# Third attention: weight centring and inverse roots moved to GpSimd, and a new order of its keys, queries and stacks between the chunks

## What was changed

- Centring: VectorE keeps the three sums over groups; the scaling and subtraction go to GpSimd, and the split of the bias rows into three bfloat16 parts goes to GpSimd (differences) and ScalarE (copies).
- Inverse roots: the square root on ScalarE and the reciprocal on VectorE go. VectorE makes a first guess from the bits of the variance, and GpSimd refines it in three Newton steps, twelve operations for each of the six names.
- Order: among the chunks the queries come after chunk 2 instead of 3, the keys of batch 3 after chunk 4 instead of 5, the stacks after chunks 2, 4, 5 and the last instead of 1, 4, 6 and the last; the first query stack gets a room of its own and follows the last key stack at once; all four downs of the second half stand among the scores. The small table difference ("lutd") is made earlier on VectorE.

The core of the diff (GpSimd, ScalarE, VectorE, TensorE in this order; renamed counters are left out):

```diff
         def copied(k):
 
...
+            def center(i):
+
+                v, mean = CENTERED[i]
+                wide = [v.shape[0], v.shape[1], HD2] if len(v.shape) == 3 else [v.shape[0], v.shape[1], v.shape[2], HD2]
+                pool.wait_ge(w2_sum, i + 1)
+                link(pool.tensor_scalar(mean, mean, 1.0 / HD2, None, ALU.mult))
+                pool.tensor_tensor(v, v, mean.unsqueeze(len(wide) - 1).to_broadcast(wide), ALU.subtract).then_inc(
+                    bias_step if i == 2 else w2_ready, 1)
+
+            def bias_rest(n):
+
+                pool.wait_ge(bias_step, 2 * n)
+                pool.tensor_tensor(bias_rows, bias_rows, bias3, ALU.subtract).then_inc(bias_step, 1)
+
+            def inverse_root(name):
+
+                lo, n = (4, TPH) if name[0] == "q" else (0, 2)
+                half, root, part = m2[:, lo:lo + n, :], r2[:, lo:lo + n, :], r2[:, lo + n:lo + 2 * n, :]
+                pool.wait_ge(seed2, norm2(name))
+                for i in range(3):
+                    link(pool.tensor_tensor(part, root, root, ALU.mult))
+                    link(pool.tensor_tensor(part, part, half, ALU.mult))
+                    link(pool.tensor_scalar(part, part, -1.0, 1.5, ALU.mult, ALU.add))
+                    last = pool.tensor_tensor(root, root, part, ALU.mult)
+                    if i < 2:
+                        link(last)
+                last.then_inc(root2, 1)
+
+            in_units(4)
+            hidden(4)
+            center(0)
+            in_units(5)
+            hidden(5)
+            center(1)
+            in_units(6)
+            hidden(6)
+            center(2)
+            in_units(7)
+            bias_rest(1)
+            hidden(7)
+            bias_rest(2)
+            ln_pow(6, 0)
+            ln_pow(6, 1)
+            ln_pow(7, 0)
+            inverse_root("k0")
+            ln_pow(7, 1)
             ln_pow(8)
+            for name in ("k1", "k2", "q0", "k3"):
+                inverse_root(name)
...
-            def deviations(name):
-
-                lo, n = (4, TPH) if name[0] == "q" else (0, 2)
-                act.wait_ge(var2, norm2(name))
-                act.activation(r2[:, lo:lo + n, :], m2[:, lo:lo + n, :], ACT.Sqrt, scale=1.0 / HD2, bias=qk_eps[:, 0:1]).then_inc(dev2, 1)
+
+            def bias_high():
+
+                act.wait_ge(bias_step, 1)
+                act.copy(bias3, bias_rows).then_inc(bias_step, 1)
+
+            def bias_mid():
+
+                act.wait_ge(bias_step, 3)
+                act.copy(bias3[32:64], bias_rows[32:64])
+                act.copy(bias3[64:96], bias_rows[64:96]).then_inc(bias_step, 1)
+
+            def bias_low():
+
+                act.wait_ge(bias_step, 5)
+                act.copy(bias3[64:96], bias_rows[64:96]).then_inc(w2_ready, 1)
@@ -1110,7 +1178,14 @@
                 elif c == 5:
                     silu_pair(TPH + 3)
                     hidden_out(TPH + 2)
+                    bias_high()
+                elif c == 2:
+                    act.wait_ge(ld_2, LD2)
+                    act.copy(pick.rearrange("p a m -> p (a m)"), pick_rows).then_inc(w2_ready, 1)
+                elif c == 6:
+                    bias_mid()
             hidden_out(NT - 1)
+            bias_low()
             ln_apply(6, 0)
             ln_out(6, 0)
             squares("k0")
@@ -1119,7 +1194,6 @@
             values_out(0)
             ln_apply(7, 0)
             ln_out(7, 0)
-            deviations("k0")
             ln_apply(7, 1)
             ln_out(7, 1)
@@ -1147,38 +1221,34 @@
                 return v.unsqueeze(2).to_broadcast([P, 2 * H2, n, HD2])
 
             silu(0, 1, 0)
+            ln_apply(8)
             squares("k1")
             values_out(1)
             silu(0, 1, 1)
+            ln_out(8)
+            silu(0, 1, 2)
             stack_even(0)
-            ln_apply(8)
-            deviations("k1")
-            silu(0, 1, 2)
-            ln_out(8)
             keys_high(1)
             keys_mid(1)
+            squares("k2")
+            values_out(2)
+            squares("q0")
             silu(0, 1, 3)
-            squares("k2")
-            squares("q0")
-            values_out(2)
             silu(0, 1, 4)
-            deviations("k2")
-            deviations("q0")
+            squares("k3")
+            values_out(3)
             stack_even(1)
+            keys_high(2)
+            keys_mid(2)
             silu(0, 1, 5)
-            keys_high(2)
-            squares("k3")
-            keys_mid(2)
-            values_out(3)
+            stack_even(2)
+            stack_high(0)
+            keys_high(3)
             silu(0, 1, 6)
-            deviations("k3")
-            stack_even(2)
-            keys_high(3)
+            stack_mid(0)
+            keys_mid(3)
             silu(0, 1, 7)
-            keys_mid(3)
-            stack_high(0)
             stack_even(3)
-            stack_mid(0)
             stack_even(B)
...
-            def center(v, mean):
-
-                wide = [v.shape[0], v.shape[1], HD2] if len(v.shape) == 3 else [v.shape[0], v.shape[1], v.shape[2], HD2]
-                link(dve.tensor_reduce(mean, v, AX.X, ALU.add))
-                link(dve.tensor_scalar(mean, mean, 1.0 / HD2, None, ALU.mult))
-                return dve.tensor_tensor(v, v, mean.unsqueeze(len(wide) - 1).to_broadcast(wide), ALU.subtract)
...
 
                 lo, n, v = (4, TPH, qs[int(name[1])]) if name[0] == "q" else (0, 2, k_sq)
                 dve.wait_ge(sq2, norm2(name))
-                dve.tensor_reduce(m2[:, lo:lo + n, :], v, AX.X, ALU.add).then_inc(var2, 1)
+                half, root = m2[:, lo:lo + n, :], r2[:, lo:lo + n, :].bitcast(I32)
+                link(dve.tensor_reduce(half, v, AX.X, ALU.add))
+                link(dve.tensor_scalar(half, half, 0.5 / HD2, 0.5 * QK_EPS, ALU.mult, ALU.add))
+                link(dve.tensor_scalar(root, half.bitcast(I32), 1, None, ALU.logical_shift_right))
+                dve.tensor_scalar(root, root, -1.0, ROOT_SEED, ALU.mult, ALU.add).then_inc(seed2, 1)
 
             def normed(name):
 
                 b = int(name[1])
                 lo, n, v = (4, TPH, qf[b % 2]) if name[0] == "q" else (0, 2, kf)
                 r, flat_r = r2[:, lo:lo + n, :], r2[:, lo:lo + n, :].rearrange("p t h -> p (t h)")
-                dve.wait_ge(dev2, norm2(name))
-                link(dve.reciprocal(r, r))
+                dve.wait_ge(root2, norm2(name))
+                if name[0] == "k":
             gate(0, 0, 2)
             ffn0_round(4)
+            group_sums(*CENTERED[0])
             gate(0, 0, 3)
-            center_weights(0)
             ffn0_gated(5)
+            group_sums(*CENTERED[1])
+            group_sums(*CENTERED[2])
             gate(0, 0, 4)
             ffn0_round(5)
-            center_weights(1)
             ffn0_add(4)
             ffn0_gated(6)
             gate(0, 0, 5)
             ffn0_round(6)
-            center_weights(2)
             ffn0_add(5)
-            center_weights(3)
             ffn0_gated(7)
             layer_norm_stats(6, 0)
             gate(0, 0, 6)
+            dve.wait_ge(ld_i2, 16 * 5)
+            lp = lut[:, :].rearrange("p (k two) -> p k two", two=2)
+            dve.tensor_tensor(lutd[:, :], lp[:, :, 1], lp[:, :, 0], ALU.subtract)
 
             gate(0, 1, 0)
             variances("k1")
-            stack_odd(0)
             gate(0, 1, 1)
             normed("k1")
+            gate(0, 1, 2)
+            stack_odd(0)
             keys_rest(1)
-            gate(0, 1, 2)
             keys_low(1)
-            gate(0, 1, 3)
             variances("k2")
             variances("q0")
+            gate(0, 1, 3)
+            normed("k2")
             gate(0, 1, 4)
-            normed("k2")
             normed("q0")
+            variances("k3")
             stack_odd(1)
             keys_rest(2)
+            keys_low(2)
             gate(0, 1, 5)
-            variances("k3")
-            keys_low(2)
+            stack_odd(2)
+            normed("k3")
+            stack_rest(0)
+            keys_rest(3)
             gate(0, 1, 6)
-            normed("k3")
-            stack_odd(2)
-            keys_rest(3)
+            stack_low(0)
+            keys_low(3)
             gate(0, 1, 7)
-            keys_low(3)
-            ffn_add(0, 1, 0)
-            stack_rest(0)
             stack_odd(3)
-            stack_low(0)
             stack_odd(B)
             for h in range(H2):
                 maxima(0, h)
                 if h % HPB == HPB - 1 and h < H2 - 1:
-                    ffn_add(0, 1, h // HPB + 1)
+                    ffn_add(0, 1, h // HPB)
             maxima_parts(0)
             stack_rest(1)
+            ffn_add(0, 1, TPH - 1)
...
                 if c == 0:
                     keys_values(1)
                 elif c == 1:
+                    ln_transpose(8)
+                elif c == 2:
+                    pe.wait_ge(xnT_done, xnT_count(8))
                     stack_keys(0)
-                elif c == 2:
```

(117 more changed lines are left out.)

4 lines of the change are left out of this document (2 added, 2 removed).

## What the kernel has to compute

```python
def _ln(t, w, b):                      # per head of 16 columns
    m = jnp.mean(t, axis=-1, keepdims=True)
    v = jnp.var(t, axis=-1, keepdims=True)
    return (t - m) * jax.lax.rsqrt(v + EPS) * w + b      # EPS = 1e-6

def _attn(q, k, v):
    s = jnp.einsum('bhqd,bhkd->bhqk', q, k) * SCALE
    p = jax.nn.softmax(s, axis=-1)
    return jnp.einsum('bhqk,bhkd->bhqd', p, v)

# feed-forward layer ahead of it (L1): hidden size 256, inner size 1024
gate, up, down = x @ w_gate.T, x @ w_up.T, (silu(gate) * up) @ w_down.T
```

## The kernel as it stood

| | before |
| --- | --- |
| time, median of 3 runs (range) | 992.24 us (991.56 to 992.71) |
| the profiled execution: time / span | 989.88 us / 988.1 us |
| granted TensorE clock, mean of the span | 0.955 |
| busy, share of the span: TensorE / VectorE / ScalarE / GpSimd | 871.6 us, 88% / 653.4, 66% / 546.9, 55% / 366.3, 37% |
| 500 to 556 us (first half of L1 layer): TensorE busy, granted clock | 43.51 of 56.00 us, 0.88 |
| 556 to 579 us | 23.00 of 23.00 us, 1.00 |
| 579 to 611 us (chunks of the second half) | 24.10 of 32.00 us, 0.90 |
| 611 to 641 us (chunks, and stacks) | 24.14 of 30.00 us, 0.88 |
| 641 to 665 us (first scores and downs) | 18.17 of 24.00 us, 0.88 |
| 665 to 988 us (the rest) | 293.83 of 323.00 us, 0.97 |

### Profiler output for the unedited kernel

The page is one execution under the profiler, slowest core; times in us unless marked ns, Lnnn a source line. Parts: engine busy times, 40 slices in busy tenths (PEclk is TensorE's granted clock), DMA queues, the critical chain, the costliest instruction groups (busy, mean ns, idle before and its releaser), DMA issues.

```text
span 988.1 us, 13238 instructions
## 1 busy us (share of the span) xinstructions
PE 871.6 (88%) x4462; PEld 615.1 (62%) x4466; DVE 653.4 (66%) x1237; ACT 546.9 (55%) x1026; POOL 366.3 (37%) x257
## 2 busy tenths in 40 slices
PE   4797799999999999987887997779788899999998
PEld 3355587777777787754433754468677775554646
DVE  4337789899999989787766344475898862353211
ACT  2477577777778777975331564627677761112110
POOL 1211577787877778648342310021000000600000
PEclk8899799999999999999997998889899999899999
DMA  4003000000100000110210200000000003000000
GB/s 131 17 0 144 17 17 16 16 16 16 32 16 16 16 19 1 49 43 1 77 35 1 86 1 0 1 1 2 1 1 2 1 1 136 1 0 1 17 5 22
DMA packets 12572, 24.00 MB, mean 24 GB/s; under 512 B 4376, under 2 KB 8208, under 8 KB 11376
## 3 DMA queue, kind: packets, MB, share of 16 engines
q1 hardware_dynamic: 12096, 20.27, 6.4%
q10 hardware_dynamic: 432, 3.15, 0.8%
HBM read 22.37 MB, written 1.05 MB: 24 GB/s over the span
## 4 chain that ended last, share of the span: by engine, by line
PE 39%; DVE 11%; ACT 4%; issue 3%; POOL 1%; DMA 0%; ACTq 0%; DVEq 0%
PE PS L2488 16%; PE PS L2500 7%; PE PS L2675 3%; DVE max_groups L1891 2%; PE PS L2405 1%; PE PS L2275 1%; PE PS L2009 1%; PE PS L2348 1%; PE PS L2659 1%; PE PS L2440 1%; PE PS L2422 1%; PE PS L2660 1%; ACT regB L1077 1%; ACT regC L1197 1%; DVE regB L1937 1%
## 5 line engine op out<-in xcount | busy, mean ns | idle before, releaser
L583 POOL TENSOR_TENSOR X<-X,xn 128x512 f32<-128x512 f32 x62 | 103.5, 1669 | 68.8 <-ACT xn L829 68.0
L542 POOL TENSOR_SCALAR veps<-mv 128x4 f32<-128x4 f32 (+1 forms) x20 | 5.8, 292 | 298.8 <-DVE mv L1270 293.6
L1354 DVE TENSOR_SCALAR_CACHE_REDUCE regA<-PS,nrq 128x256 bf16<-128x256 f32 x128 | 56.0, 474 | 37.8 <-PE PS L2084 36.0
L1377 DVE TENSOR_TENSOR_SCAN regB<-regB 128x1024 f32<-128x1024 f32 x30 | 78.6, 2620 | 1.2 <-POOL regA L662 1.0
L576 POOL TENSOR_TENSOR y<-y,regB 128x1024 f32<-128x1024 f32 x32 | 75.5, 2362 | 9.4 <-DVE regB L1388 9.3
L853 ACT ACTIVATE regA<-PS,nb,rq 128x256 f32<-128x256 f32 x128 | 72.0, 575 | 11.7 <-DVE regA L1354 10.9
L2675 PE MATMUL PS<-regA 128*128 128x128 f32 x512 | 71.3, 284 | 4.0 <-ACT regA L1210 3.9
L2106 PE MATMUL PS<-regA 128*128 128x256 f32 x256 | 67.0, 384 | 7.3 <-DVE qss L1341 7.3
L2488 PE MATMUL PS<-xnT,regB 128*128 128x512 f32 x128 | 64.3, 650 | 8.9 <-DVE regA L1551 7.6
L2675 PEld LDWEIGHTS PS<-regA 128*128 128x128 f32 x512 | 64.5, 197 | 7.5 <-ACT regA L1210 6.5
L2084 PE MATMUL PS<-regA 128*128 128x256 f32 x256 | 67.8, 388 | 0.0
(11 more groups left out here) (310 smaller groups left out, 2084.5 us busy)
## 6 DMA issues: line engine op xcount, KB each, us to landing
regA<-in_W SPq DMA_DIRECT2D x16, 384.0 KB, 3.1
regB<-in_wg SPq DMA_DIRECT2D x2, 1024.0 KB, 6.3
regB<-in_wu SPq DMA_DIRECT2D x2, 1024.0 KB, 7.8
X<-in_x SPq DMA_DIRECT2D x1, 1024.0 KB, 8.9
regC<-in_wg ACTq DMA_DIRECT2D x1, 1024.0 KB, 6.0
regC<-in_wu ACTq DMA_DIRECT2D x1, 1024.0 KB, 8.0
regC<-in_wd ACTq DMA_DIRECT2D x1, 1024.0 KB, 11.1
regB<-in_wd SPq DMA_DIRECT2D x1, 1024.0 KB, 4.7
```

The source lines that it names most:

```text
L583: pool.tensor_tensor(xt, xt, part, ALU.add).then_inc(x0_add, 1)
L1354: ins = dve.tensor_scalar(spill[:, i, q, :], bank(S_BANK + i)[:, q * S:(q + 1) * S], nrq[par][:, t:t + 1], None, ALU.mult, ALU.min, accum_ ...
L1377: dve.tensor_tensor_scan(v(hs), v(decays), v(dBu), 0.0, ALU.mult, ALU.add).then_inc(scan_done, 1)
```

## Expected

TensorE was taken to set the time, its idle time before and after 556 to 579 us being winnable. First half 7, chunks 6 and scores 3 us sum to 16 us: 992 less 16 gives 976 us, range 967 to 985 us.

## Measured

The edit saved 2.3% of the run time.

The changed kernel takes 970.32 us (median; 967.66 to 970.81) against 992.48 us for the kernel before: a ratio of 0.9769, 95% interval 0.9746 to 0.9792, or 22 us won. The profiled execution took 970.81 us, with a span of 969.0 us.

A forecast was written before the change was run, and what follows sets the result against it.

The forecast's parts named there:

- First half of the L1 layer: VectorE relieved of centring and bias split: 6 us waiting and 3 us slow clock won, less 2 us; about 7 us.
- Chunks: Second half's chunks: queries a chunk earlier, against waits of 6.78 and 2.41 us; net 6 us won.
- Third key stack: Chunks of the second half: coming only one chunk after the second stack, it should wait some 2 us.
- Scores: Last down fills the 3.89 us wait for the maxima, second query stack finishes later in the loop; net 3 us.
- Roots: Chunks of the second half: the square roots and their table loads go; no separate size given.
- Queries: Chunks of the second half: queries a chunk earlier leave room for the Newton steps; no separate size given.
- The way to a slower kernel that was named: Newton chains on the path, 4 us each, GpSimd traffic delaying VectorE: some 24 us lost, near 997 us; slower 0.05.

## Review

### Why the prediction was right, and where it was small

The forecast was 976 us by 16 us of gain; 970.32 us was measured, 22 us of gain, inside the range of 967 to 985 us. The direction and the places were right. Stretches of time are compared below between points that TensorE passes in both traces: the first half of the L1 layer, the chunks of its second half, the first scores, and the attention loop over the first batch.

The main cause is the new order of the work among the chunks, on TensorE and on the engines that feed it: with the old order put back alone, the kernel took 983.71 us, 13.4 us more. The second cause is VectorE's relief of the centring and the bias split: with these put back alone it took 979.93 us, 9.6 us more. Where the inverse roots are taken made no difference that was measured (970.89 us with the square roots put back alone), nor did the place of the downs (970.55 us, with a scatter that could hide some 4 us). Which of the other moves of the new order carries its gain was not put to the test.

- First half of the L1 layer, forecast 7 us: 6 us of waiting and 3 us of slow clock won, 2 us given back by bias work on GpSimd ahead of a LayerNorm root. The stretch went from 61.94 to 51.30 us, 10.6 us won: 6.3 us of waiting, from which 1.16 us at the LayerNorm transposes is already taken, and 4.4 us of clock. So each of the three terms was a little off, and all to the same side: the two waits were 7.0 us, the two slow sets stood 4.45 us above two fast ones of 3.60 us in the prediction's own rows, and less was given back. With the work back on VectorE, waits of 1.59 and 5.40 us returned exactly; with only the two weight blocks back, the first alone, and 2.4 us. So the long bias chain is the larger part, about 6.4 us.
- Chunks, forecast 6 us: this term was mis-sized most, with 11.5 us won. The waits were summed well: 15.22 us before and 8.89 us after, 6.3 us won. But the slow clock behind the waits, which was counted in the first half, was left out here: TensorE's products in this stretch, without the down that moved, took 57.35 us before and 52.17 us after, at a granted clock of 0.89 and 1.00. That is 5.2 us more. Not all of it is sure to come: with the two weight blocks put back, at the same order, TensorE's products in chunks and scores took 72.41 instead of 69.66 us, and the two stretches 1.6 us more.
- Third key stack, forecast to wait some 2 us: 1.17 us.
- Scores, forecast 3 us, after what the later second query stack takes back in the loop. The wait for the maxima fell from 3.89 to 0.43 us. With the downs put back, chunks and scores lose 2.5 us and the loop wins 1.8 us, so filling that wait with a down is worth 0.7 us by the traces. The sign of both was right, and the term was too large.
- Roots, forecast to save the chunks' square roots and table loads: they save 2.9 us there and cost 2.7 us in the attention loop, where VectorE waits 1.85 us for GpSimd's twelve operations on the second query half, with the maxima of the next batch behind it. This loss was not foreseen. With the old chain, of a square root between two table loads of 1.28 us on ScalarE, VectorE had other work in the meantime and did not wait.
- Queries, forecast to have room for the Newton steps: they had, by 0.2 us. VectorE's first scaling of the queries ended at 596.90 us, and TensorE came to the transposes that wait for it at 597.11 us.
- The way to a slower kernel that was named, Newton chains of 4 us each on the path, came true only where the order leaves no room: a chain takes 3.8 us on 32 columns (549.66 to 553.46 us) and 5.6 us for the second query half. With the old order put back, chunks and scores took 97.03 us with the Newton chains and 95.07 us in the kernel before; in the new order the transposes that wait for the queries start without idle time.

The misses partly cancel, and that is luck: first half and chunks gave 3.6 and 5.5 us more than forecast, while scores and loop together, forecast to win 3 us, came out at 0.6 us lost (4.6 us won in the scores, counting the down that moved there, and 5.2 us lost in the loop).

The 13.4 and 9.6 us add up to 23 us, near the 22 us measured. By the ratios to the kernel before, each taken beside it, the parts are 14 and 13 us, with intervals of some 3 and 5 us, so the sum proves little. The stretches tell more: with the centring back, chunks and scores took 79.11 us against 78.98 us, and with the order back, the first half took 51.30 us as in the changed kernel. The two parts hardly touch.

The Trainium skill, in "Perfetto Trace Analysis", section "Optimizing Scalar/DVE Operations", says that moving work between GpSimd and VectorE might not help, since they share a read port. Here moving it to GpSimd and ScalarE helped by 9.6 us: GpSimd had been busy for 18.14 us of the first half's 61.94 us, while VectorE's order was on TensorE's path; the measurement decides.

### What to carry to other kernels

Where one engine is nearly always busy, first ask how early its program asks for each input, and how much other work stands between an input's making and its use. A new order of queries, key stacks and downs was worth about 13 us, and other arithmetic for the same inputs made no difference that was measured. A wait of some microseconds on TensorE is to be counted with the slow clock that may follow it: in both stretches that added 4 to 5 us to 6 us of waiting, though the same waits did not bring it every time. And a long chain of dependent operations costs time where the engine that waits for its end has urgent work behind that wait: the same Newton steps saved 2.9 us among the chunks and cost 2.7 us in the loop.

### What the runs showed of the hardware

A tiny VectorE operation can take as long as what is left of a GpSimd operation. The table difference on 128x8 elements took 2.60 us before the change. Timelines of GpSimd and VectorE, kernel before:

```profile
642.22 7.02 POOL L719 TENSOR_TENSOR regC<-regC 96x4096 bf16<-96x4096 f32 x1 [54.56 <-DVE regB L1854]
...
646.66 2.60 DVE L1921 TENSOR_TENSOR lutd<-lut 128x8 f32<-128x8 f32 x1
```

And in the changed kernel:

```profile
567.00 1.04 POOL L561 TENSOR_TENSOR rstd<-veps,neghalf 128x4 f32<-128x4 f32 x1
...
567.18 0.16 DVE L1909 TENSOR_TENSOR lutd<-lut 128x8 f32<-128x8 f32 x1
```

VectorE's operation that takes 2.60 us ends at 649.26 us, and GpSimd's of 7.02 us at 649.24 us. The Trainium skill, in "SBUF — State Buffer", section "SBUF: two separate sides", calls the port pair that the two engines share "an exclusive lock, not a bandwidth split", which the one that starts first holds for its whole instruction, also against a VectorE operation with two SBUF inputs; for VectorE's operation of 2.60 us the trace agrees. For the one beside a short GpSimd operation it does not: GpSimd's power on 128x4 elements had begun at 567.00 us and ran for 1.04 us, and VectorE's operation took 0.16 us in the middle of it (the profile's page calls GpSimd's spans rough).

The centring paid for this before the change. Timelines of GpSimd and VectorE, kernel before:

```profile
514.78 1.91 POOL L662 TENSOR_TENSOR regA<-regA,mx_s 128x1024 bf16<-128x1024 fp8e4 x1 [1.20 <-DVE regA L1523]
...
515.26 1.46 DVE L1627 TENSOR_SCALAR m<-m 128x32 f32<-128x32 f32 x1
```

The scaling of 32 columns took 1.46 us here and 0.18 us for the first weight block (at 507.42 us); it ended at 516.72 us, when GpSimd's operation ended at 516.69 us. For the bias rows the same step took 1.26 us and ended so too (528.47 and 528.44 us). That is some 2.4 us of the centring's time on VectorE.

The Newton chains did not slow VectorE so: the scaling of keys on VectorE took 0.69 us beside them, as before. But VectorE slowed the chains. For the second query half, three steps took 0.70, 0.74 and 0.69 us, where the same operations take 0.29 and 0.32 us in the rest of the chain, and each ended 0.12 to 0.15 us after a VectorE copy that had begun before it (670.75 us with 0.74 us, behind the copy from 670.59 to 671.35 us). These 1.2 us are part of the 1.85 us that VectorE then waits for the chain.

The granted clock of TensorE came back whole in a stretch that still has waits: 1.00 through all of 511 to 641 us in the changed kernel, with fifteen waits of at most 1.77 us, where it was 0.89 in the first half and the chunks before, with waits of 5.40 and 6.78 us. Behind those, TensorE's products ran for a while near the lower of its two levels: the transposes behind the wait of 6.78 us took 1.94 us, against 1.06 us without a wait, between the full clock of 2.4 GHz and half of it.

The length of a wait alone doesn't decide it. Behind a wait of 1.59 us the same eight products took 5.40 us in the kernel before, and 3.70 us with the centring put back or only its two weight blocks. Behind waits of 1.77 and 0.96 us eight products took 3.65 us in the changed kernel, and 6.21 us with the two weight blocks put back. What else decides it, these runs do not show.
